# An attention rebuilt so that the scores are made twice, the second time with the keys on the rows

### What is the reference?

```python
B, T, D, H, HD, E = 8, 164, 256, 16, 16, 8          # sizes of this case: 36 image + 128 text rows in each batch
h = concat([patches @ W.T + b + pos_embd, txt], axis=1)
x = layernorm(h)
q, k, v = (split(x @ W.T + b) for W, b in ((Wq, bq), (Wk, bk), (Wv, bv)))   # 16 heads of 16
q_stp, k3, v3 = q @ Wqs.T + bqs, k @ Wks.T + bks, v @ Wvs.T + bvs
cross_kv = jnp.cross(k3, v3, axis=-1)
scores = (einsum('bhqd,bhkd->bhqk', q, k) + einsum('bhqc,bhkc->bhqk', q_stp, cross_kv)) * temp
out = einsum('bhqk,bhkd->bhqd', softmax(scores, axis=-1), v)
h = h + out.reshape(B, T, D) @ Wo.T + bo
x = layernorm(h)                                     # then one of 8 experts for each row
gate_scores = softmax(x @ Wg + bg)
o = silu(x @ W1 + b1) @ W2 + b2                      # of the expert with the highest gate score
h = h + o * its gate score
```

### Which lines change?

Batches are projected in pairs: one product then has 328 columns where it had 164. The stacks hold 57 rows for each head where they held 60, with one more row on which the second scores use a one (keys) and the negated maximum (queries). Scores are made once as before, with queries on the rows, for the maxima alone. The maxima of four pairs of heads are transposed together, negated by VectorE, and put by two DMAs, which ScalarE issues, into the queries' stack. Six steps behind, the second scores are made with the keys on the rows and the maximum already subtracted; ScalarE takes one exponential of 656 columns straight into the operand of the value products, and the transposes of the probabilities and their copies are gone. The sums of the softmax stand in other rows for each group of heads, ScalarE copies the value products out, GpSimd adds the sums, and VectorE normalises a batch at once. The loops are unrolled into 72 steps. The buffers of the attention now share memory with five of the eight experts of W1, which load later; so do most loads of W2. The write of the routing table is issued by ScalarE.

```diff
-HR = 20
+HR = HD + 3
+MROW = 3 * HR
+LAG = 6
+PAIRS = B * H // 2
+STEPS = 72
...
+        def place(m):
+            return m // 16, m // 8, m % 16 // 8, m % 8
...
+            def stack_q(dd):
+                sp.wait_ge(ql_ok, 4 * dd + 4)
+                if dd >= 2:
+                    sp.wait_ge(st_ps, 16 * (dd - 1))
+                for j in range(4):
+                    for part, src in enumerate((qh, ql, qh)):
+                        row = 64 * (j % 2) + HR * part
+                        sp.dma_start(qb[dd % 2][row:row + HR, j // 2:H // 2:2, :].bitcast(F32),
+                                     src[32 * j:32 * j + HR, :, :].bitcast(F32)).then_inc(qs_in[dd % 2], 16)
+            def stack_k(dd):
+                sp.wait_ge(kl_ok, 4 * dd + 4)
+                if dd >= 2:
+                    sp.wait_ge(st_ps, 16 * (dd - 1))
+                for j in range(4):
+                    for part, src in enumerate((kh, kh, kl)):
+                        row = 64 * (j % 2) + HR * part
+                        sp.dma_start(kb[dd % 2][row:row + HR, j // 2:H // 2:2, :].bitcast(F32),
+                                     src[32 * j:32 * j + HR, :, :].bitcast(F32)).then_inc(ks_in[dd % 2], 16)
...
+            stack_q(0)
+            stack_k(0)
+            sp.wait_ge(ld_img, 16 * B)
+            load_w1(4)
+            stack_q(1)
+            stack_k(1)
+            write_rows(0)
+            stack_q(2)
+            stack_k(2)
+            write_rows(1)
+            write_rows(2)
+            stack_q(3)
+            stack_k(3)
+            write_rows(3)
             sp.wait_ge(v_ok, B)
+            for e in range(4):
+                load_w1(e)
+            sp.wait_ge(qs_in[1], stacked(3))
+            sp.wait_ge(ks_in[1], stacked(3))
+            write_rows(4)
+            sp.wait_ge(hb_ok, B)
+            for e in range(4):
                 load_w2(e)
+            sp.wait_ge(st_ps, 48)
+            for e in range(4, E):
+                load_w2(e)
+            write_rows(5)
+            write_rows(6)
...
+            sp.wait_ge(st_ps, PAIRS)
+            sp.wait_ge(pv_ps, 4 * B)
             sp.dma_start(late_s[:, :], late).then_inc(ld_late, 16)
             sp.dma_start(bg_s[:, :], bg.partition_broadcast(C)).then_inc(ld_late, 16)
             write_rows(B - 1)
+            sp.wait_ge(lg_ps, B)
+            for e in range(5, E):
+                load_w1(e)
...
+                passes(bank[(7, 5, 6, 7)[g]][:, 0:T2], lambda d: wqh[:, d, P * g:P * g + P],
+                       lambda d: wql[:, d, P * g:P * g + P], lambda d: xth[:, d, :], lambda d: xtl[:, d, :]).then_inc(q_ps, 1)
...
-                    mm(bank[c][0:C, 0:2 * T], qb[:, u, p, C * c:C * c + C], kb[:, u, p, :, :],
-                       start=True, stop=True).then_inc(s_ps, 1)
+            def scores(m):
+                dd, b, i, p = place(m)
+                if m % 16 == 0:
+                    pe.wait_ge(qs_in[dd % 2], stacked(dd))
+                    pe.wait_ge(ks_in[dd % 2], stacked(dd))
+                if m:
+                    pe.wait_ge(mx_ok, m)
+                if m and m % 4 == 0:
+                    pe.wait_ge(nm_ok, m // 4)
                 for c in range(2):
+                    for x in range(2):
+                        r, t0 = 64 * x, T * i
+                        last = mm(bank[x][0:C, T * c:T * c + T], qb[dd % 2][r:r + MROW, p, t0 + C * c:t0 + C * c + C],
+                                  kb[dd % 2][r:r + MROW, p, t0:t0 + T], start=True, stop=True)
+                last.then_inc(s_ps, 1)
+            def turn_maxima(hb):
+                pe.wait_ge(mx_ok, 4 * hb + 4)
+                for c in range(2):
+                    at_ = T2 + C * c
+                    last = nc.tensor.transpose(bank[0][0:8, at_:at_ + C],
+                                               mx[:, hb % 2, c, :, :].rearrange("q x p -> q (x p)"), ident82)
+                last.then_inc(tr_ps, 1)
+            def shifted_scores(m):
+                dd, b, i, p = place(m)
+                if m % 4 == 0:
+                    pe.wait_ge(m_in[m // 4 % 2], shifted(m // 4))
+                if m == 0:
+                    pe.wait_ge(ones_in, 64)
+                if m:
+                    pe.wait_ge(ex_ok, m)
+                for k in range(2):
+                    for x in range(2):
+                        r, t0 = 64 * x, T * i
+                        last = mm(bank[2 + x][0:C, T * k:T * k + T], kb[dd % 2][r:r + MROW + 1, p, t0 + C * k:t0 + C * k + C],
+                                  qb[dd % 2][r:r + MROW + 1, p, t0:t0 + T], start=True, stop=True)
+                last.then_inc(st_ps, 1)
...
-                        for c in range(2):
-                            at_ = P * (2 * k + c)
-                            last = nc.tensor.transpose(bank[2 + x][0:C, at_:at_ + P],
-                                                       pr[:, p % 4, c, x, C * k:C * k + C], ident)
+                pe.wait_ge(ex_ok, m + 1)
+                for k in range(2):
+                    for j in range(4):
+                        last = mm(bank[4][32 * j:32 * j + 32, 0:T], V[0:C, b % 3, k, 4 * g + j, :],
+                                  pt[0:C, (m - 1 + j // 2) % 4, j % 2, k, :], start=(k == 0), stop=(k == 1))
...
+            def pieces(dd, r):
+                if dd < DUOS:
+                    if r == 0:
+                        turn_x(dd, 0)
+                        turn_x(dd, 1)
+                    elif r == 1:
+                        cross_operands(dd)
+                    elif r == 3:
+                        q_group(dd, 0)
+                        q_group(dd, 1)
+                    elif r == 4:
+                        q_group(dd, 2)
+                        q_group(dd, 3)
+                    elif r in (5, 6, 7, 8):
+                        k_group(dd, r - 5)
+                    elif r == 9:
+                        v_rows(dd, 0)
+                    elif r == 14:
+                        v_rows(dd, 1)
+                if dd >= 2:
+                    if r in (2, 10) and 2 * dd - 4 + r // 10 < B - 1:
+                        out_projection(2 * dd - 4 + r // 10)
+                    elif r in (5, 13) and 2 * dd - 4 + r // 13 < B - 1:
+                        turn_rows(2 * dd - 4 + r // 13)
+                    elif r == 7 or r == 14:
+                        gate(2 * dd - 4 + r // 14)
+            for r in range(16):
+                pieces(0, r)
+            for n in range(STEPS):
+                if n % 4 == 0 and 4 <= n <= PAIRS:
+                    turn_maxima(n // 4 - 1)
+                if 0 <= n - LAG < PAIRS:
+                    shifted_scores(n - LAG)
+                if n % 2 == 0 and 0 < n - LAG - 1 < PAIRS:
+                    weigh_values(n - LAG - 1)
+                if n < PAIRS:
+                    scores(n)
+                pieces(n // 16 + 1, n % 16)
+                if n == STEPS - 4:
+                    pe.wait_ge(v_ok, B)
+                    pe.wait_ge(lg_ok, B - 2)
+                    out_group(0)
+                elif n == STEPS - 2:
+                    out_group(1)
+            out_group(2)
+            out_group(3).then_inc(o_ps, 1)
...
+            def exps(m):
+                act.wait_ge(st_ps, m + 1)
+                if m >= 4:
+                    act.wait_ge(pv_ps, (m - 4) // 2 + 1)
+                fn(pt[0:C, m % 4, :, :, :].rearrange("p x k t -> p x (k t)"), pair23[0:C, :, 0:T2], ACT.Exp).then_inc(ex_ok, 1)
+            def place_maxima(hb):
+                act.wait_ge(nm_ok, hb + 1)
+                dd, b, i, p = place(4 * hb)
+                for x in range(2):
+                    row = 64 * x + MROW
+                    act.dma_start(qb[dd % 2][row:row + 1, p:p + 4, T * i:T * i + T].bitcast(F32),
+                                   nm[4 * x:4 * x + 4, hb % 2, :].bitcast(F32)).then_inc(m_in[hb % 2], 16)
+            def keep_sums(m):
+                dd, b, i, p = place(m)
+                act.wait_ge(pv_ps, m // 2 + 1)
+                if p == 1 and b >= 2:
+                    act.wait_ge(ao_ok, b - 1)
+                fn(AOraw[:, b % 2, p // 2, :], bank[4][:, 0:T], ACT.Copy).then_inc(aor_ok, 1)
...
+            act.wait_ge(tab_ok, 1)
+            dst = rows_dram[0:NTOK, D:ROW].rearrange("(b p) w -> p b w", p=C)
+            for a, b in PARTS:
+                act.dma_start(dst[a:b], tab[a:b, :, :]).then_inc(rows_out, 16)
...
+            def find_max(m):
+                dve.wait_ge(s_ps, m + 1)
+                v.tensor_reduce(mx[:, m // 4 % 2, :, :, m % 4].rearrange("q c x -> q x c"),
+                                pair01[0:C, :, 0:T2].rearrange("p x (c t) -> p x c t", c=2), AX.X, ALU.max).then_inc(mx_ok, 1)
+            def keep_maxima(hb):
+                dve.wait_ge(tr_ps, hb + 1)
+                if hb >= 2:
+                    dve.wait_ge(m_in[hb % 2], shifted(hb - 2))
+                v.tensor_scalar(nm[:, hb % 2, :], bank[0][0:8, T2:T2 + T], -1.0, None, ALU.mult).then_inc(nm_ok, 1)
...
+            def normalise(b):
```

(319 more changed lines are left out.)

487 lines of the change are left out of this document (143 added, 344 removed).

### What does the profiler show before the change?

One profiled execution on the slowest core, in us unless ns is written; L12 is line 12 of the kernel. 1 busy time (PEld: TensorE's weight loads), 2 busy tenths in 40 slices (PEclk: granted clock), 3 DMA queues, 4 the chain that ended last, 5 costly groups with the idle time before them and its releaser, 6 DMA issues.

```text
span 502.5 us, 9193 instructions
## 1 busy us (share of the span) xinstructions
PE 428.0 (85%) x2762; PEld 333.1 (66%) x2763; DVE 244.7 (49%) x752; ACT 233.4 (46%) x609; POOL 99.0 (20%) x121
## 2 busy tenths in 40 slices
PE   2929499799999999999999897328999999999980
PEld 1819478687787888878888664223767676676760
DVE  0352146476666766667757755642333433333320
ACT  1221257565656756567575654102544554544330
POOL 9124003040130401204021000011121313222110
PEclk9965679899999999999999999557999999999996
DMA  8900212154124141241413484651001001010000
GB/s 214 291 15 19 59 24 55 44 202 128 44 64 131 35 142 26 65 127 40 142 23 67 126 289 145 200 174 36 22 26 32 24 29 38 21 42 12 11 0 0
DMA packets 39156, 40.02 MB, mean 80 GB/s; under 512 B 6663, under 2 KB 35190, under 8 KB 39006
## 3 DMA queue, kind: packets, MB, share of 16 engines
q1 hardware_dynamic: 35870, 34.76, 24.4%
q0 software_dynamic: 3264, 5.00, 3.9%
HBM read 26.66 MB, written 3.72 MB: 60 GB/s over the span
## 4 chain that ended last, share of the span: by engine, by line
PE 73%; DVE 7%; ACT 3%; SPq 3%; issue 3%; DMA 1%; POOL 0%; DVEq 0%; ACTq 0%; POOLq 0%
PE bank L474 13%; PE bank L701 13%; PE bank L717 12%; PE bank L610 10%; PE bank L628 7%; PE bank L512 5%; SPq L367 3%; PE bank L708 3%; PE bank L598 3%; ACT pr L824 2%; DVE mx L1030 2%; PE bank L534 1%; DMA kb<-kl 1%; PE bank L526 1%; PE bank L694 1%
## 5 line engine op out<-in xcount | busy, mean ns | idle before, releaser
L824 ACT ACTIVATE pr<-bank,negmx 82x164 f32<-82x164 f32 x256 | 79.9, 390 | 46.2 <-DVE negmx L1036 46.2
L1030 DVE TENSOR_REDUCE mx<-bank 82x2 f32<-82x328 f32 x128 | 57.5, 489 | 63.0 <-PE bank L598 62.8
L610 PE MATMUL bank<-cst,pr 128*82 128x128 f32 x512 | 69.9, 280 | 0.0
L701 PE MATMUL bank<-W1s,xt 128*128 x144 | 67.4, 612 | 0.6 <-ACT xt L866 0.6
L717 PE MATMUL bank<-W2s,ht 128*128 x288 | 65.2, 380 | 2.0 <-ACT ht L873 2.0
L814 ACT ACTIVATE prt<-bank 82x656 f32<-82x656 f32 x64 | 45.8, 715 | 44.1 <-PE bank L610 43.2
L610 PEld LDWEIGHTS bank<-cst,pr 128*82 128x82 f32 x512 | 53.5, 122 | 15.0 <-issue 9.5
L717 PEld LDWEIGHTS bank<-W2s,ht 128*128 128x128 f32 x288 | 53.4, 190 | 9.2 <-issue 2.7
L873 ACT ACTIVATE ht<-bank,b1c 128x128 f32<-128x128 f32 x144 | 39.2, 384 | 33.0 <-PE bank L708 33.0
L628 PE MATMUL bank<-prt,V 128*32 128x164 f32 x512 | 49.0, 311 | 3.6 <-ACT prt L814 3.5
L598 PE MATMUL bank<-kb,qb 128*82 128x328 f32 x128 | 37.8, 365 | 10.7 <-DMA kb<-kl 9.4
(11 more groups left out here) (171 smaller groups left out, 662.3 us busy)
## 6 DMA issues: line engine op xcount, KB each, us to landing
W1s<-in_w SPq DMA_DIRECT2D x8, 1024.0 KB, 5.1
W2s<-in_w SPq DMA_DIRECT2D x8, 1024.0 KB, 8.5
kb<-kh SPq DMA_DIRECT2D x64, 51.2 KB
qb<-qh SPq DMA_DIRECT2D x96, 25.6 KB
kb<-kl SPq DMA_DIRECT2D x32, 51.2 KB
rows_dram<-Hs SPq DMA_DIRECT2D x8, 160.0 KB
qb<-ql SPq DMA_DIRECT2D x48, 25.6 KB
b_s<-in_b SPq DMA_DIRECT2D x1, 1024.0 KB, 5.8
```

Of the source, the lines that this page charges most:

```text
L610: last = nc.tensor.transpose(bank[2 + x][0:C, at_:at_ + P], pr[:, p % 4, c, x, C * k:C * k + C], ident)
L701: last = mm(bank[n][:, :], xt[:, d, :], W1s[:, bass.ds(e, 1), d, 512 * n:512 * n + 512], start=(d == 0), stop=(d == DC - 1))
L824: last = fn(pr[0:C, p % 4, c, x, :], bank[c][0:C, T * x:T * x + T], ACT.Exp, bias=negmx[:, p, c, x:x + 1])
L1030: v.tensor_reduce(mx[:, p, c, :], bank[c][0:C, 0:2 * T].rearrange("p (h t) -> p h t", h=2), AX.X, ALU.max).then_inc(mx_ok, 1)
```

### How fast was the old version?

| | before |
|---|---|
| time, median of 3 runs | 504.56 us (504.16 to 505.42) |
| span of the profiled execution | 502.5 us |
| TensorE busy | 428.0 us (85%) |
| TensorE weight loads (beside the products) | 333.1 us (66%) |
| VectorE busy | 244.7 us (49%) |
| ScalarE busy | 233.4 us (46%) |
| GpSimd busy | 99.0 us (20%) |
| mean granted TensorE clock | 0.920 of full speed |
| chain that ended last, TensorE's share | 73% |
| its largest lines | L474 13% (projections), L701 13% and L717 12% (experts), L610 10% (transposes of the probabilities), L628 7% (values), L512 5% (output projection), L598 3% (scores) |

### Faster or slower?

The kernel now needs 55.6% more time.

The changed kernel takes 784.39 us (783.75 to 786.73) where the kernel before takes 504.56 us: a ratio of 1.556, with a 95% interval of 1.552 to 1.560. The forecast was 468 us.

The account below looks back on a forecast made before the run. TensorE was taken to bound the attention: 64 + 14 - 37 - 4, about 37 us less; first scores 11 us later against some 9 us saved, 2 us added for late maxima. Forecast 468 us, between 442 and 497.

Parts of the forecast that it names:

- the price of a stack's transfer: Stacks before the first scores: each transfer takes 0.77 us to issue and the last 2.27 us to land.
- The way to a slower kernel that was named: Attention: new hand-overs idle TensorE, clock falls to 0.50 for half of it, about 565 us; chance of slower 0.11.
- The sum: Attention: the time change is counted by TensorE's work, in the durations of the chain of waits.
- 37 less by the products: Attention on TensorE: transposes save 64 us, paired projections 14; split scores add 37 us, turned maxima 4.
- 9 less by one batch less in the loop: Attention loop: one batch less is projected inside it, saving some 9 us.
- 2 more for the maxima: Attention: transfers of the maxima that land late, with weights loading in its last quarter, add 2 us.
- The first scores were put 11 us later: Start of the attention: first scores wait for two batches' pieces and their whole stack, 11 us later.
- both engines off the path: ScalarE and VectorE get less work and stay off the path; no size given.

### Why was the prediction wrong?

The main cause: a head's part of the stacks shrank from 20 rows to 19, and a transfer of 19 rows keeps only 1.06 of the 16 DMA engines busy. With 20 rows and everything else changed the kernel takes 491.9 us instead of 784.4, so the row count costs 292.5 us, and the rest of the change together makes the kernel 12 us faster than before. With 19 rows and nothing else changed the old kernel takes 692.4 us instead of 504.2.

- **The step that failed** was the price of a stack's transfer. The prediction took 0.77 us to issue and 2.27 us to land from the old trace, where the rows were 20, and read the diff's 19 rows as the same thing. One transfer took about 4.1 us (97.4 KB at 24 GB/s), the 24 of a pair of batches about 98 us, and the first scores of the four pairs waited 299 us in all for their stacks. With 20 rows the first scores of one pair and of the next lie 47 to 57 us apart, so transfers of 98 us couldn't hide behind a pair. The mistake was to carry over a row's duration without asking what shape it had been measured on. Of the two shape changes only the rows mattered: with 20 rows a transfer of 102.5 KB was issued in the same 0.77 us as the old one of 51.2 KB.
- **What sets the number of engines.** While a stack was moved, 19 rows kept 1.06 engines busy on average, 20 rows 8.9, and 21 rows 6.5, with 492.6 us for the whole kernel; so neither a multiple of 16 packets nor an even number is needed. The Trainium skill, page "DMA: Bandwidth & Descriptors", section "Why a DMA increments its semaphore by 16 and not by 1", states that a copy is dealt over the largest number of engines up to 16 that divides the slowest dimension of both sides. By that rule 19 rows take 1 engine, 20 take 10 and 21 take 7; the three traces agree. Other counts weren't run.
- **The way to a slower kernel that was named** was another: hand-overs that leave TensorE idle and bring its clock to half, 565 us. In the changed kernel the clock did fall to 0.50, but in the empty stretches, where TensorE had nothing to run: from 85 to 148 us it made no product at all. A milder form of what was named is in the run with 20 rows, as the next points show.
- **The sum took TensorE's work for time.** With 20 rows, where the stacks don't hide it, the attention from the first scores to the last gate took 241.8 us against 257.5 before: about 16 us less, where the forecast's terms (37 less by the products, 9 less by one batch less in the loop, 2 more for the maxima) made about 44. The work did go: TensorE was busy 186.3 us there against 240.2, 54 us less where the forecast had 46. But it was idle 55.5 us against 17.3, 38 us more, of which the sum had only the 2 us of the maxima. That the kernel with 20 rows still lands inside the range, 24 us above the forecast, is luck in part: 8 us more work went than forecast, and the part behind the last gate took 176.2 us where it had taken 182.4, which no term had. The sum's own terms also gave 471.6 us in all (504.6 - 37 + 11 - 9 + 2), not 468, and the 9 us were given without a working.
- **Products cheaper, idle time dearer.** With 20 rows, four score products of 164 columns took 0.33 us at their quickest, 0.08 us each where up to 0.11 was taken, and sixteen value products 0.70 us where eight had taken 0.69 and were expected to go on doing so. But TensorE's mean granted clock over this attention was 0.76 against 0.97; in three successive stretches it was 0.89, 0.81 and 0.64, where most of the old attention ran at 1.00. The output projection of a batch took 3.45 us before and 4.9 to 5.1 us in the stretch at 0.64. How the lost time divides between the hand-overs from step to step (maximum, turn, transfer, second scores) and the clock wasn't tried.
- **The transfers of the maxima** were given 2 us and cost 6.5: with 20 rows and the weights loaded later, the attention took 235.4 us instead of 241.9 (one run), and TensorE's wait for these transfers fell from 12.7 to 2.2 us. With the weights loading at 217 GB/s beside them, three of them landed 5.0 to 6.5 us after their issue; one that TensorE waited for earlier in the same run, without such loads, landed after 2.35 us.
- **What held, and what did not beside it.** The first scores were put 11 us later by the prediction; with 20 rows they came 10.2 us later (72.88 against 62.64), and with 19 rows 88 us later (150.59). VectorE and ScalarE did get less work, 200 and 166 us busy against 245 and 233. But the prediction had also put both engines off the path, and for VectorE that missed: with 20 rows its share of the chain that ended last was 15%, where it had been 7%.

### What carries over to other kernels?

Read the row count of a transfer as carefully as its bytes: here one row less, 5% of the bytes, took the stack's transfers from about nine engines' work to that of one. A duration read from a trace holds for the shape it was read on; when a diff changes the outer size of a transfer, look in the DMA view for the share of the 16 engines, where 6.6% (one engine's work) gave it away here. And when an engine's saturated stretch is cut into hand-overs, price the idle time and the clock that it loses as well as the products that it saves.

### What did the runs show of the hardware?

- With 19 rows, the issue of a 97.4 KB transfer on SyncE took 0.70 and 0.63 us for the first two of a stack and 3.7 to 4.3 us from the fourth on, and the last one landed 16.29 us after its issue began. With 20 rows and 102.5 KB the issue took about 0.77 us throughout and the last landed after 3.04 us. So slow issue was the sign, in SyncE's queue, that few engines were at work.
- With 1.06 engines busy, packets of 1312 bytes moved at 24 GB/s, and the old kernel's 19-row transfers, with packets of 656 bytes and 1.09 engines busy, at 21 GB/s.
- Value products on four column groups in turn cost 0.70 us for sixteen at their quickest (1.25 us in the stretches of low clock); with two in a row on the same group, eight cost 0.69 us. The order was changed together with the rows (128 to 82), so which of the two did it stays open.
